# Edge rows copied from two small tables by ScalarE, tiles normalized one by one, the last tanh moved

## The edit

The DMA transfers that filled the edge rows of all keys and of query buffers 0 to 3 are gone. Two transfers, issued by ScalarE after its second copy of a transposed tile, bring one row set for queries and one for keys (32 partitions x 512 bf16 each) into the new tile edges, and 16 copies by ScalarE spread them: four pairs of key heads, eight single key heads in slots 5 to 15, and four query buffers. Buffers 4 and 5 are loaded as before. VectorE now normalizes tile 0 before it finishes the statistics of tile 1, and tile 2 before it begins tile 3; TensorE's order in the prologue places tile 0's projections between the transposes accordingly. The tanh of tile 7 moves from two slots after its projection to the sixth slot of the ninth step, and its gate product to the slot after that.

```diff
--- before.py
+++ after.py
@@ -50,6 +50,7 @@
 KROWS = P // 2
 KCOLS = HALF // 2
 FIRST_HEADS = 2
+Q_SPREAD = 4
 
 
 
@@ -153,7 +154,7 @@
 
 BY_TILE = [("E", 0, 0), ("O", 0, 0)]
 _e, _o = (projection([job]) for job in BY_TILE)
-PROLOGUE = ([("T", 0), ("T", 1), _e[0], _o[0], ("T", 2), _e[1], _o[1], ("T", 3), _e[2], _o[2], _e[3], _o[3]]
+PROLOGUE = ([("T", 0), _e[0], ("T", 1), _o[0], _e[1], ("T", 2), _o[1], ("T", 3), _e[2], _o[2], _e[3], _o[3]]
             + projection([("K", 0), ("E", 0, 1), ("O", 0, 1)]) + _v
             + _f[:F_AHEAD] + woven(_f[F_AHEAD:A0_CHUNKS], a_units(0)) + _f[A0_CHUNKS:M0_AT] + [("M", 0)]
             + woven(_f[M0_AT:], a_units(1)[:EARLY_A]))
@@ -307,6 +308,7 @@
 STORE_SLOT = {}
 IN_PARTS = tuple(range(6))
 TURNS = (1, 0, 4)
+TANH_LAST = FIRST[KV] + 5
 POOL_GATES = [t for t in range(NT) if t != HT]
 for m in (3, 4, 5):
     r = JOB_END[TILE_JOBS[m][-1]] + 1
@@ -332,8 +334,9 @@
 for t in range(HT, NT):
     z = JOB_END["F", t]
     DVE_SIDE[z + 1].append(("Y", t))
-    ACT_SIDE[z + 2].append(("TANH", t))
-    (POOL_SIDE if t in POOL_GATES else DVE_SIDE)[z + 3].append(("G", t))
+    tanh = TANH_LAST if t == WHOLE else z + 2
+    ACT_SIDE[tanh].append(("TANH", t))
+    (POOL_SIDE if t in POOL_GATES else DVE_SIDE)[tanh + 1].append(("G", t))
 
 
 for s in range(STEPS - 1):
@@ -366,6 +369,11 @@
     SP_SIDE[W_FIRST - 15 + 2 * c].append(("WO", c))
 for half in range(2):
     SP_SIDE[STORE_SLOT[3] + 3 + 8 * half].append(("KLATE", half))
+
+
+K_SPREAD = [0, 2, 4, 6] + list(range(KV, 2 * KV))
+for g, z in zip(range(KV, 2 * KV), (5, 6, 7, 10, 11, 13, 14, 15)):
+    ACT_SIDE[z].append(("KEDGE", g, 1))
 SPLITS = {s: 4 + s // KV for s in range(STEPS)}
 SPLIT_BASE = {s: sum(SPLITS[j] for j in range(s)) for s in range(STEPS)}
 
@@ -423,6 +431,7 @@
         a_T = sb("a_T", [P, NC, HALF])
         y_f = sb("y_f", [P, 2, D])
         gate = sb("gate", [P, NT, D])
+        edges = sb("edges", [P, 2, BANK], BF16)
 
 
         o_t = xn
@@ -433,8 +442,10 @@
         wf_loaded, wo_loaded, bias_loaded = sem("wf_loaded"), sem("wo_loaded"), sem("bias_loaded")
         table_loaded = [sem("table_q_loaded"), sem("table_k_loaded")]
         consts = sem("consts")
-        k_edge_loaded = [sem(f"k_edge_loaded{i}") for i in range(2)]
-        q_edge_loaded = [sem(f"q_edge_loaded{i}") for i in range(QBUF)]
+        edges_loaded = sem("edges_loaded")
+        k_edge_spread = sem("k_edge_spread")
+        q_edge_spread = [sem(f"q_edge_spread{i}") for i in range(Q_SPREAD)]
+        q_edge_loaded = {i: sem(f"q_edge_loaded{i}") for i in range(Q_SPREAD, QBUF)}
         q_cleared = [sem(f"q_cleared{i}") for i in range(QBUF)]
         wf_scaled = sem("wf_scaled")
         ln_step = sem("ln_step")
@@ -674,12 +685,8 @@
                     eng.dma_start(
                         q_stack[DATA_ROWS:ROWS, n % QBUF, h * HALF:(h + 1) * HALF].rearrange("c (b q) -> c b q", q=STRIP),
                         m_rows[0:3 * BLOCKS, h * STRIP:(h + 1) * STRIP]).then_inc(m_loaded[h], 16)
-            elif kind == "KEDGE":
-                heads = slice(0, FIRST_HEADS) if n == 0 else slice(FIRST_HEADS, 2 * KV)
-                count = heads.stop - heads.start
-                eng.dma_start(k_stack[DATA_ROWS:P].rearrange("a n g t -> a (n g) t")[:, heads, :],
-                             edge_k[:, None, :].to_broadcast([P - DATA_ROWS, count, HALF])).then_inc(
-                                 k_edge_loaded[n], 16)
+            elif kind == "EDGES":
+                eng.dma_start(edges[DATA_ROWS:P, n, :], edge_k if n else edge_q).then_inc(edges_loaded, 16)
             elif kind == "TABLE":
 
                 for m in ((1, 2) if n == 0 else (0,)):
@@ -742,9 +749,9 @@
             sp.dma_start(scale_bc[:, :], wscale.rearrange("(a n) -> a n", a=1).to_broadcast([P, D])).then_inc(
                 wf_loaded, 16)
 
-            for name in ([("KEDGE", 0), ("QEDGE", 0), ("STORE", 0, 0), ("STORE", 0, 1), ("STORE", 0, 2), ("KFIRST", 0, (2,)),
-                          ("KFIRST", 0, (1,)), ("KFIRST", 0, (0,)), ("BIAS", 0), ("QEDGE", 1), ("QLOAD", 1), ("KEDGE", 1),
-                          ("KLOAD", 0), ("QEDGE", 2), ("QLOAD", 2), ("MLOAD", 0), ("QEDGE", 3), ("QLOAD", 3),
+            for name in ([("STORE", 0, 0), ("STORE", 0, 1), ("STORE", 0, 2), ("KFIRST", 0, (2,)),
+                          ("KFIRST", 0, (1,)), ("KFIRST", 0, (0,)), ("BIAS", 0), ("QLOAD", 1),
+                          ("KLOAD", 0), ("QLOAD", 2), ("MLOAD", 0), ("QLOAD", 3),
                           ("STORE", 2, 0), ("STORE", 2, 1), ("STORE", 2, 2), ("TABLE", 1), ("QEDGE", 4), ("QLOAD", 4)]):
                 side(name)
 
@@ -864,9 +871,12 @@
                         if hf:
 
                             pe.wait_ge(k_late[g // HT], 48)
-                        pe.wait_ge(k_edge_loaded[0 if n < FIRST_HEADS else 1], 16)
+                        pe.wait_ge(k_edge_spread, K_SPREAD.index(n - n % 2 if n < KV else n) + 1)
                         pe.wait_ge(q_loaded[n % QBUF], 48 * (n // QBUF + 1))
-                        pe.wait_ge(q_edge_loaded[n % QBUF], 16)
+                        if n % QBUF < Q_SPREAD:
+                            pe.wait_ge(q_edge_spread[n % QBUF], 1)
+                        else:
+                            pe.wait_ge(q_edge_loaded[n % QBUF], 16)
                         if n >= QBUF:
                             pe.wait_ge(q_cleared[n % QBUF], 16 * (n // QBUF))
                     for i in range(count):
@@ -1117,7 +1127,8 @@
                     side(name)
 
 
-            for name in [("LN", 0), ("LN", 1), ("NORM", 0), ("NORM", 1), ("LN", 2), ("LN", 3), ("NORM", 2), ("NORM", 3)]:
+            for name in [("LN", 0), ("LN", 1, 0), ("NORM", 0), ("LN", 1, 1), ("NORM", 1), ("LN", 2), ("NORM", 2), ("LN", 3),
+                         ("NORM", 3)]:
                 side(name)
             run([("T", 2)], [("LN", HT), ("LN", HT + 1)])
             for m in (1, 0):
@@ -1197,6 +1208,19 @@
                         act.wait_ge(done, 16 * n)
                     act.wait_ge(m_turned, n + 1)
                     nc.scalar.copy(m_rows[0:3 * BLOCKS, :], bank_of(name)[0:3 * BLOCKS, 0:P]).then_inc(m_copied, 1)
+                elif kind == "KEDGE":
+
+                    act.wait_ge(edges_loaded, 32)
+                    hf, g = divmod(n, KV)
+                    nc.scalar.copy(k_stack[DATA_ROWS:P, hf, g:g + name[2]],
+                                   edges[DATA_ROWS:P, 1, None, :].to_broadcast([P - DATA_ROWS, name[2], HALF])).then_inc(
+                                       k_edge_spread, 1)
+                elif kind == "QEDGE":
+
+                    act.wait_ge(edges_loaded, 32)
+                    nc.scalar.copy(q_stack[DATA_ROWS:P, n, :].rearrange("a (n b) -> a n b", b=BANK),
+                                   edges[DATA_ROWS:P, 0, None, :].to_broadcast([P - DATA_ROWS, R, BANK])).then_inc(
+                                       q_edge_spread[n], 1)
                 elif kind == "T":
 
                     wait_turned(act, name)
@@ -1208,11 +1232,13 @@
                     nc.scalar.activation(gate[:, n, :], y_f[:, n % 2, :], ACT.Tanh, scale=0.5).then_inc(tanh_done, 1)
 
 
-            for name in [("T", 0), ("T", 1), ("T", 3), ("PART", 1, 0), ("STORE", 1, 0), ("PART", 0, 0), ("PART", 0, 1),
+            for name in [("T", 0), ("T", 1), ("EDGES", 0), ("EDGES", 1), ("T", 3), ("KEDGE", 0, 2), ("QEDGE", 0),
+                         ("PART", 1, 0), ("STORE", 1, 0), ("PART", 0, 0), ("PART", 0, 1),
                          ("PART", 1, 1), ("STORE", 1, 1), ("QLOAD", 0, (0,)), ("EVAC", ("E", 0, 1)), ("STORE", 1, 2),
-                         ("EVAC", ("O", 0, 1)), ("QLOAD", 0, (1, 2)), ("EVAC", ("V", 0)), ("TANH", 0),
-                         ("PART", 2, 0), ("TANH", 1), ("PART", 2, 1), ("M", 0), ("TANH", 2)]:
-                if name[0] in ("STORE", "QLOAD"):
+                         ("EVAC", ("O", 0, 1)), ("QLOAD", 0, (1, 2)), ("EVAC", ("V", 0)),
+                         ("QEDGE", 1), ("QEDGE", 2), ("KEDGE", 2, 2), ("TANH", 0), ("PART", 2, 0), ("QEDGE", 3),
+                         ("TANH", 1), ("PART", 2, 1), ("M", 0), ("KEDGE", 4, 2), ("TANH", 2), ("KEDGE", 6, 2)]:
+                if name[0] in ("STORE", "QLOAD", "EDGES"):
                     transfer(act, name)
                 else:
                     side(name)
```

## The computation

```python
xn = layernorm(x)
q, k, v = rope(heads(xn @ wq)), rope(heads(xn @ wk)), heads(xn @ wv)
scores = einsum('bhqd,bhkd->bhqk', q, k) / HEAD_DIM ** 0.5
probs = softmax(where(causal, scores, -inf))
s = einsum('bhqk,bhkd->bhqd', probs, v) @ wo
g = silu(xn @ (wf * scale[:, None]).T + bias)
out = x + s * g
```

## Baseline

| what | value |
|---|---|
| time, median of 2 runs (range) | 322.52 us (321.92 to 323.12) |
| the profiled execution, its time | 321.64 us |
| the profiled execution, span of its slowest core | 320.0 us |
| spans of its eight cores | 315.6 to 320.0 us |
| TensorE matmul busy | 302.9 us (95%) |
| VectorE busy | 239.5 us (75%) |
| ScalarE busy | 192.0 us (60%) |
| GpSimd busy | 132.9 us (42%) |
| DMA traffic | 17506 packets, 24.28 MB |

### Its profile

How to read it: one execution, slowest core, us unless ns; L and a number is a source line. 1 busy time by engine, 2 the same in 40 slices (tenths; PEclk the granted TensorE clock), 3 DMA queues, 4 the chain that set the end, 5 groups by cost and what they waited for, 6 DMA issues and landing times.

```text
span 320.0 us, 13883 instructions; the slowest of 8 cores (315.6 to 320.0 us)
## 1 busy us (share of the span) xinstructions
PE 302.9 (95%) x6063; PEld 181.1 (57%) x6063; DVE 239.5 (75%) x439; ACT 192.0 (60%) x435; POOL 132.9 (42%) x205
## 2 busy tenths in 40 slices
PE   6899988999998989999999999999999999999993
PEld 6866334575555766556647556556555555644560
DVE  3668877656997758988997877869999999920245
ACT  2114035554566638565686665666978788798950
POOL 5301969246666776525642033034212221213333
PEclk9999999999999999999999999999999999999998
DMA  6994596841224330640301004004020010000003
GB/s 161 299 299 120 127 183 126 208 126 38 51 45 103 94 78 3 190 114 3 86 4 45 11 3 121 4 3 119 5 53 3 19 40 5 4 4 2 0 3 133
DMA packets 17506, 24.28 MB, mean 76 GB/s; under 512 B 5294, under 2 KB 11302, under 8 KB 17318
## 3 DMA queue, kind: packets, MB, share of 16 engines
q1 hardware_dynamic: 16198, 21.69, 27.0%
q10 hardware_dynamic: 1248, 1.70, 1.8%
HBM read 17.16 MB, written 6.03 MB: 72 GB/s over the span
## 4 chain that ended last, share of the span: by engine, by line
PE 77%; DVE 10%; DMA 6%; issue 2%; ACT 2%; SPq 1%; POOL 0%; DVEq 0%; ACTq 0%
PE st L933 19%; PE pp L775 18%; PE o_ps L966 17%; PE pp L882 14%; DVE mp L997 6%; PE pp L822 2%; DMA x_t<-x 2%; PE pp L891 2%; DMA bias_bc<-bias 2%; ACT probs L1231 2%; PE pp L781 2%; DMA k_parts<-parts 2%; DVE y_f L1077 1%; PE pp L961 1%; PE pp L910 1%
## 5 line engine op out<-in xcount | busy, mean ns | idle before, releaser
L1231 ACT ACTIVATE probs<-st 128x512 f32<-128x512 f32 (+3 forms) x384 | 168.2, 492 | 74.2 <-PE st L933 71.9
L997 DVE TENSOR_REDUCE mp<-pp 128x1 f32<-128x512 f32 (+10 forms) x297 | 172.2, 625 | 38.0 <-PE pp L891 26.0
L933 PE MATMUL st<-q_stack,k_stack 99*32 99x512 bf16 (+15 forms) x1536 | 131.9, 312 | 1.0 <-ACT probs L1231 0.8
L882 PE MATMUL pp<-k_stack,q_stack 96*32 96x512 bf16 (+15 forms) x1432 | 114.8, 312 | 2.9 <-DVE mp L997 1.6
L1319 POOL TENSOR_SCALAR_AFFINE_SELECT probs<-probs 128x512 f32<-128x512 f32 x64 | 40.9, 639 | 104.5 <-ACT probs L1231 104.5
L966 PE MATMUL o_ps<-probs,v_ones 128*32 128x512 f32 (+3 forms) x704 | 78.6, 483 | 0.5 <-issue 0.4
L933 PEld LDWEIGHTS st<-q_stack,k_stack 99*32 99x32 bf16 x1536 | 56.7, 96 | 38.2 <-ACT probs L1231 15.7
L882 PEld LDWEIGHTS pp<-k_stack,q_stack 96*32 96x32 bf16 x1432 | 51.4, 95 | 40.3 <-issue 17.8
L891 PE MATMUL pp<-k_stack,q_stack 128*32 128x32 bf16 (+1 forms) x980 | 48.6, 186 | 0.5 <-issue 0.4
L891 PEld LDWEIGHTS pp<-k_stack,q_stack 128*32 128x32 bf16 x980 | 33.8, 97 | 15.2 <-issue 10.9
L775 PE MATMUL pp<-w_f,xn_T 128*32 128x512 f32 x256 | 33.5, 594 | 1.7 <-DVE y_f L1077 1.5
(11 more groups left out here) (88 smaller groups left out, 256.6 us busy)
## 6 DMA issues: line engine op xcount, KB each, us to landing
q_stack<-q_parts SPq DMA_DIRECT2D x15, 192.0 KB, 4.2
q_parts<-parts SPq DMA_DIRECT2D x9, 256.0 KB, 5.2
x_t<-x SPq DMA_DIRECT2D x8, 256.0 KB, 7.7
q_stack<-q_parts SPq DMA_DIRECT2D x15, 128.0 KB, 3.9
out<-x_t SPq DMA_DIRECT2D x6, 256.0 KB, 2.2
w_qk<-wqk SPq DMA_DIRECT2D x5, 256.0 KB, 9.5
cos_sin<-rope_q SPq DMA_DIRECT2D x2, 512.0 KB, 6.6
w_f<-wf SPq DMA_DIRECT2D x1, 1024.0 KB, 12.5
```

Source lines behind the costliest of these rows:

```text
L882: mm = nc.tensor.matmul(to[rows, 0:own], q_stack[0:DATA_ROWS, n % QBUF, mine], k_stack[0:DATA_ROWS, first // HALF, g, start:start + own], ...
L933: mm = nc.tensor.matmul(st[rows, unit % ST_BANKS, a[j]:b[j]], k_stack[0:ROWS, kt // HT, s % KV, keys_of_strip(kt, j)], q_stack[0:ROWS, s % ...
L997: nc.vector.tensor_reduce(mp[:, n % 2, 0 if edge else 1, block:block + count], got[:, 0:count * width].rearrange("p (b k) -> p b k", b=cou ...
L1231: nc.scalar.activation(probs[:, z % PBUF, h, 0:n], st[:, unit % ST_BANKS, 0:n], ACT.Exp).then_inc(exp_done, 1)
```

## Expected

TensorE, busy for 95% of the span, was the bound, so only its waits, mostly in the first 45 us, could shrink. Order -1.1, transfers -0.3, copies +0.3, tanh -0.2: -1.3 us, so 321.2 us, range 319.2 to 323.0.

## Measured

The kernel needs nearly the same time, 0.43% less.

The changed kernel took 320.20 us (median of 43 runs), the kernel before 321.32 us beside it (median of 42 runs). The ratio is 0.9957, with a 95% interval of 0.9944 to 0.997: 1.4 us less (0.0043 x 321.32), between 1.0 and 1.8 us. The ratio compares undisturbed runs only and the medians hold all of them, so it isn't the quotient of the medians. The time is inside the forecast range. That range had been set from two runs of the kernel before, at 322.52 us.

A forecast was written before the change was run, and what follows sets the result against it.

The forecast's parts named there:

- Normalizing tile 2 ahead of the statistics of tile 3: Prologue: scale ready at 9.90 us, normalization began at 11.20; last 32 projection matmuls some 1.1 us sooner than 14.72.
- the rotation, the stores of keys and the bias follow: Prologue after the projections: these later steps move sooner with the projection matmuls, which begin some 1.1 us sooner.
- VectorE's wait for the bias: Prologue: the 2.50 us wait stays but ends sooner.
- The removed transfers: Edge transfers, not waited for: some 1.0 MB leave the queues, counted as 0 to 0.5 us, 0.3 us less in the sum.
- The copies on ScalarE: Two fit before its first cast; eight single-key ones between exponentials lose 0.1 to 0.5 us; +0.3 us in the sum.
- The moved tanh: ScalarE's tanh at its new place: 0 to 0.3 us of gain, 0.2 us less in the sum.
- the 0.8 us as a bound: Score matmuls waited for ScalarE only 0.8 us in all, so single-key copies were counted as 0.1 to 0.5 us loss.
- The way to the other side: Prologue: tables land at 24 us instead of under 18, ScalarE holds the first cast until 27; about 326 us.

The follow-up runs named there:

- all eight kernels: The kernel before, the changed one, and six with parts of the change: tanh; both orders; edge rows; orders and tanh; VectorE's order; TensorE's order.

## Looking back

### Why the prediction held in its sum, and where it missed

Forecast was 1.3 us less, measured are 1.4 us less (1.0 to 1.8). The main cause of the measured outcome is the new order of VectorE's and TensorE's work on the first four tiles: with these orders alone, edge rows and tanh as before, the kernel took 0.9962 of the time before (0.9933 to 0.9991), that is 1.2 us less.

- Normalizing tile 2 ahead of the statistics of tile 3, forecast 1.1 us less: right in place and size. TensorE's key projections began at 17.20 instead of 18.38 us. The forecast gave it all to VectorE's order. With VectorE's order alone they began at 17.45 us, with TensorE's order alone at 17.61 us. Either half does most of it, since TensorE can be given its tile sooner, or other work in the wait for it.
- That the rotation, the stores of keys and the bias follow: right. In the median of the cores the first row maxima began 1.05 us sooner and the bias was added 0.62 us sooner. VectorE's wait for the bias stayed, as forecast, and ended 1.03 us sooner on the slowest core. From about 50 us on the shift can't be followed in single executions, which differ by more than it; there the time of whole runs shows it, the 1.2 us above.
- The removed transfers, forecast 0.3 us less: not shown. With the edge rows alone changed the kernel took 1.0012 of the time (0.9988 to 1.0037), 0.4 us more give or take 0.8. The copies cost 0.6 us of it by the traces, which leaves 0.2 us less for the transfers, with the same 0.8 us on either side: neither the forecast nor zero is excluded.
- The copies on ScalarE, forecast 0.3 us more and at most 0.5, from the single-key ones between exponentials: right in the place, but the size is half of what was measured. A single wait of the score matmuls, 0.40 us in the profile at 93 us, arises where one of sixteen copies runs just ahead of exponentials that TensorE needs, and the stretch around it is 0.63 us longer in both kernels with the copies (11.34 instead of 10.71 us).
- The moved tanh, forecast 0.2 us less and at most 0.3: this is the step that failed most clearly, in its size. It is worth 0.51 us in the traces, outside what was allowed for it. In the profile before, the score matmuls waited for ScalarE for 0.8 us in all, and 0.59 us of them stood behind that one tanh, on every core. The prediction used the 0.8 us as a bound for the loss by copies and didn't ask where they stood.
- The way to the other side, tables that land 14 us after their issue, so that ScalarE holds back the first cast: it didn't happen. The DMA issues after the change (KB, median us to landing):

```profile
scale_bc<-scale SPq DMA_DIRECT2D x1, 256.0 KB, 13.9
...
edges<-edge_q ACTq DMA_DIRECT2D x1, 32.0 KB, 5.8
edges<-edge_k ACTq DMA_DIRECT2D x1, 32.0 KB, 7.1
```

  Two transfers of 32 KB, issued by ScalarE at 9.71 and 10.19 us, landed after 5.8 and 7.1 us, while the scale row issued by SyncE at 10.29 us, behind its other loads, needed 13.9 us. Size alone isn't the reason: in the kernel before, the 64 KB of edge rows that SyncE issued at 10.99 us took 14.0 us, and after the change the 256 KB of the bias, issued by SyncE at 34.00 us, took 6.3 us. No run issued the same load on both queues. By the Trainium skill, "DMA: Bandwidth & Descriptors", section "Queues, rings and completion order", each DMA engine takes turns between the queues that have work for it; the trace agrees in these numbers.

Terms as measured: -1.2 (orders, whole runs) -0.5 (tanh) +0.6 (copies), so -1.1 us, beside the -1.4 of the runs (1.0 to 1.8 us less). The orders were off by 0.1 us, tanh and copies by 0.3 us each and in opposite directions, and the transfers' 0.3 us isn't shown. That the sum came within 0.1 us is in part luck, since these errors cancelled.

### What to carry to other kernels

Read a small sum of waits by place: 0.59 of 0.8 us stood behind one instruction, and moving that instruction by a few slots gave 0.51 us back, with nothing lost elsewhere. Where an in-order engine prepares inputs one at a time, look for statistics or other work of the next input standing ahead of the last step of this one, and for work that the consumer could do in that wait; here the two remedies hid largely the same time and didn't add up. Removing transfers that no one waited for brought nothing that the runs could show, and the copies in their place cost 0.6 us where one ran ahead of work that TensorE needed.

### What the runs showed of the hardware

TensorE has idle times of 0.5 to 2.3 us between 48 and 120 us that no engine and no transfer of data releases, and that not every core has. One in the kernel before, on core 0 (TensorE's timeline, the idle time in brackets):

```profile
73.03 0.62 PE L775 MATMUL pp<-xn_T,w_qk 128*32 128x512 f32 x2 [2.23 <-issue]
```

The page lists a queue that carries instructions, here after the change:

```profile
q8 instruction: 48, 0.79, 1.1%
```

These are 48 packets of 16 KB. Between 40 and 120 us, all eight cores of all eight kernels have 65 such gaps of over 0.5 us, and each one ends 1.2 to 1.8 us (median 1.46) after the end of one of these packets, worked out from the trace's records of the packets:

```
kernel, core          gap ends   length   packet ended before it by
before, 0             73.03      2.23     1.34
before, 7             62.76      2.31     1.57
after, 5              48.34      1.74     1.55
after, 6              63.17      1.39     1.51
orders alone, 1       60.34      1.75     1.36
```

Counted in TensorE's own instructions (the trace's records of matmuls, weight loads and its sequencer's semaphore work, 12343 on a core), the 65 gaps stand at only seven places of the program, the same in every kernel: ahead of instruction 1211, 1723, 2236, 3515, 4027, 4283 or 4539, counted from 0. These numbers leave 187 or 188 when divided by 256. That 65 gaps should fall so by chance can be left aside.

So TensorE waited for its own instructions, which come in blocks of 256: the places and the packets both say so, though nothing was run to force such a wait. Not every block costs time: 969 packets ended between 40 and 120 us on these 64 cores, and 65 of them were followed by such a gap. None of over 0.5 us stands after 120 us; why, no run shows. The gaps explain part of the spread between cores: six of eight cores after lose 0.5 to 1.7 us by one at about 49 us, in this one execution, and that is why the first score matmuls begin at 52.14 instead of 52.36 us (medians), only 0.22 us sooner, where the maxima ahead of them were 0.89 us sooner.

The Trainium skill, "Runtime: NRT & Kernel Launch", section "Instruction fetch mechanics", has instructions come in blocks of 16 KiB, 256 in each, and calls the cost of crossing a block mostly hidden. The trace agrees on the blocks: the recorded instructions are 48.2 times 256, and there are 48 packets. On the cost it agrees for most packets, and differs for the 65, with up to 2.31 us in one gap; there the measurement decides.

ScalarE's copies of edge rows, 32 partitions of bf16, took 0.61, 1.04 and 1.89 us for 512, 1024 and 2048 elements. The groups by form after the change (busy, mean ns, idle before):

```profile
L1221 ACT COPY q_stack<-edges 32x2048 bf16<-32x2048 bf16 x4 | 7.5, 1893 | 0.0
...
L1215 ACT COPY k_stack<-edges 32x512 bf16<-32x512 bf16 x8 | 4.9, 614 | 0.2
...
L1215 ACT COPY k_stack<-edges 32x1024 bf16<-32x1024 bf16 x4 | 4.2, 1039 | 2.9 <-DMA edges<-edge_k 2.8
```

The slope is (1893 - 1039) / 1024 = 0.83 ns an element, with 0.19 us a copy on top. By the Trainium skill, "ScalarE: Activation LUTs", section "What ACT_TABLE_LOAD costs", an ACTIVATE with immediate scale and bias takes 186 ns and 0.833 ns an element. The trace agrees, here for bf16 copies on 32 partitions.
